# Output steps entered from within the last tile, with 4 of 8 experts in plain float32

## The diff under test

The number of plain experts rises from 3 to 4, and the two halves become one row of 128 steps without a break. The first four spreads wait for single banks instead of for the end of the tile's work; banks are dealt out anew. The residual goes to TensorE straight from `src_all`, within the last tile and at step 34, without the copy. In the last tile the expert sums of pairs 2 and 7 are one reduction each on VectorE. The low parts of Wo's pieces 0 and 1 are formed on VectorE in halves within the last tile; those of pieces 2 to 7 on GpSimd in halves, beside the first half's steps. The last tile's sums, reciprocal and gates become side work of the first steps, and the bias and the tails move to other steps.

```diff
-        DIRECT = 3
-        ORDER = ((0, 3, 4, 1, 5, 6, 2, 7), (3, 0, 4, 5, 1, 6, 7, 2))
+        SUM_ON_DVE = (2, 7)
+        DIRECT = 4
+        ORDER = ((0, 4, 1, 5, 2, 6, 3, 7), (4, 0, 5, 1, 6, 2, 7, 3))
...
-        TAIL_SHIFT = 31
+        TAIL_SHIFT = 27
+        PE_AT = (3, 4, 8, 27, 34)
+        DVE_AT = (3, 14, 18, 22)
+        ACT_AT = (6, 16, 20, 30)
+        ROUND_AT = (9, 16, 26, 34)
+        LOW_AT = (5, 8, 10, 12, 24, 26, 28, 31, 36, 38, 42, 44)
+        BIAS_AT = (50, 52)
...
-        acc = [(ps[:, 0, :], ps[:, 5, :]), (ps[:, 3, :], ps[:, 4, :])]
-        BC = [ps[:, 1, :], ps[:, 6, :], ps[:, 7, :], ps[:, 2, :]]
+        acc = [(ps[:, 6, :], ps[:, 7, :]), (ps[:, 3, :], ps[:, 4, :])]
+        BC = [ps[:, 2, :], ps[:, 0, :], ps[:, 1, :], ps[:, 5, :]]
...
+            def residual(hf):
+                if hf == 0:
+                    pe.wait_ge(xs_x2.sem, xs_x2.at(TILES - 1))
+                for t in range(HT):
+                    pe.matmul(acc[hf][0][:, P * t:P * t + P], src_all[:, HT * hf + t, :], ident, start=(t == 0),
+                              stop=False, skip_group_check=True)
...
                 f_value(i, 15)
+                if i == TILES - 1:
+                    residual(0)
                 f_ptrans(i)
...
             def spread_two(hf, s):
+                if hf == 1 and s < 4:
+                    pe.wait_ge(p_gm.sem, p_gm.at(0, STEPS + s - 2))
...
                 for k in (s, s + 1):
+                    if hf == 0 and k in (1, 2):
+                        pe.wait_ge(f_vg.sem, f_vg.at(TILES - 1, H - 2 + k))
+                    if hf == 0 and k == 3:
+                        pe.wait_ge(f_att.sem, f_att.at(TILES - 1))
...
-            def experts(hf, beside):
-                pe.wait_ge(p_res.sem, p_res.at(hf))
-                for t in range(HT):
-                    pe.matmul(acc[hf][0][:, P * t:P * t + P], z2_t[:, t, :], ident, start=(t == 0), stop=False,
-                              skip_group_check=True)
-                for s in range(0, AHEAD, 2):
-                    spread_two(hf, s)
-                for s in range(STEPS + LATE):
...
+            def experts(beside):
+                for t in range(2 * STEPS + LATE):
+                    ahead, s, late = t + AHEAD, t % STEPS, t - LATE
+                    if t % 2 == 0 and ahead < 2 * STEPS:
+                        if ahead == STEPS:
+                            pe.wait_ge(f_otev.sem, f_otev.at(last))
+                            pe.wait_ge(f_got.sem, f_got.at(last))
+                        spread_two(ahead // STEPS, ahead % STEPS)
+                    if t < 2 * STEPS:
+                        if t < 2 * E and s in (0, 1, 4):
+                            pe.wait_ge(wo_split.sem, {0: 2, 1: 3, 4: 4}[s])
+                        elif t < STEPS and s % (2 * E) == 0:
+                            pe.wait_ge(wo_split_pool.sem, 4 * (s // (2 * E)))
+                        main(t // STEPS, s)
+                    if late >= 0 and not direct(late % STEPS):
+                        low(late // STEPS, late % STEPS)
...
# VectorE
+                if i == TILES - 1 and h % 2 == 1 and h // 2 in SUM_ON_DVE:
+                    dve.wait_ge(f_vg.sem, f_vg.at(i, h + 1))
+                    dve.tensor_reduce(v[:, h - 1:h + 1, 0:HD],
+                                      gy[:, h % 4 - 1:h % 4 + 1, :, :].rearrange("p k e n -> p k n e"), AX_X,
+                                      ALU.add).then_inc(f_esd.sem, 1)
...
-            d_sum(TILES - 1)
-            for k in range(2):
-                wo_low(k)
-            dve.wait_ge(fs_src.sem, fs_src.at(TILES - 1))
-            dve.wait_ge(xs_keep.sem, xs_keep.at(TILES - 1))
-            dve.tensor_copy(z2_t, src_all[:, 0:HT, :]).then_inc(p_res.sem, 1)
-            d_divide(TILES - 1)
-            dve.wait_ge(f_es.sem, f_es.at(TILES - 1))
             experts(0, first_half)
-            dve.tensor_copy(z2_t, src_all[:, HT:2 * HT, :]).then_inc(p_res.sem, 1)
-            tail_take(0)
-            tail_take(1)
-            tail_bias()
-            experts(1, lambda s: early_tails(s, ((0, 5), (1, 9), (2, 25), (3, 29), (4, 30), (5, 31)), tail))
+            experts(1, second_half)
...
# GpSimd
+            def wo_low(k, part):
+                own = slice(DIRECT, MID) if part == 0 else slice(MID, E)
+                pool.wait_ge(wo_rounded.sem, k + 1)
+                pool.tensor_tensor(wo_part[1][:, k, own, :], wo_now[:, k, own, :],
+                                   wo_part[0][:, k, own, :].bitcast(F32), ALU.subtract).then_inc(wo_split_pool.sem, 1)
+            def first_half(s):
+                if s in LOW_AT:
+                    n = LOW_AT.index(s)
+                    wo_low(2 + n // 2, n % 2)
```

More of the change, by code:

```diff
@@ L302, in sum_bank, with last_sum_bank @@
             return ps[:, 2 + a, 0:HP]
+        def last_sum_bank(a):
+            return ps[:, 3 + a, 0:HP]
         def oT_banks(i):
@@ L342, in build @@
         f_y, f_vg, f_es = sem("f_y", H), sem("f_vg", H), sem("f_es", 3 * H // 2)
+        f_esd = sem("f_esd")
+        SUM_ON_DVE = (2, 7)
+        ON_POOL = [pair for pair in range(HP) if pair not in SUM_ON_DVE]
         STEPS = HP * E
-        DIRECT = 3
-        ORDER = ((0, 3, 4, 1, 5, 6, 2, 7), (3, 0, 4, 5, 1, 6, 7, 2))
+        DIRECT = 4
+        ORDER = ((0, 4, 1, 5, 2, 6, 3, 7), (4, 0, 5, 1, 6, 2, 7, 3))
         PER_PAIR = E - DIRECT
@@ L350, in build @@
         VEC_LOADS, FF_LOADS = 2, 2
-        p_res, p_bc, p_gm, p_main = sem("p_res"), sem("p_bc", STEPS), sem("p_gm", STEPS), sem("p_main", STEPS)
-        wo_rounded, wo_split, p_hi = sem("wo_rounded"), sem("wo_split"), sem("p_hi", SPLIT_STEPS)
+        p_bc, p_gm, p_main = sem("p_bc", STEPS), sem("p_gm", STEPS), sem("p_main", STEPS)
+        wo_rounded, wo_split, wo_split_pool, p_hi = sem("wo_rounded"), sem("wo_split"), sem("wo_split_pool"), sem("p_hi", SPLIT_STEPS)
         p_lo, p_low = sem("p_lo", SPLIT_STEPS), sem("p_low", SPLIT_STEPS)
         WO_PIECES = H // 2
-        TAIL_SHIFT = 31
+        TAIL_SHIFT = 27
         AHEAD = 4
+        MID = (DIRECT + E + 1) // 2
+        PE_AT = (3, 4, 8, 27, 34)
[4 more added lines that the diff above has]
+        BIAS_AT = (50, 52)
         def early_tails(s, at, tail):
@@ L398, in build @@
                    for w in (wo_hi, wo_lo)]
-        g_ring = [gy[:, k, :, :].rearrange("p e n -> p (e n)") for k in range(4)]
-        g_ring += [x_att[:, 8 * k:8 * k + 8, :].rearrange("p h s -> p (h s)") for k in range(RING - 4)]
+        g_ring = [x_att[:, 8 * k:8 * k + 8, :].rearrange("p h s -> p (h s)") for k in range(RING - 4)]
+        g_ring += [gy[:, k, :, :].rearrange("p e n -> p (e n)") for k in range(4)]
         wo_now = big_w[:, :, :].rearrange("p (a b) n -> p a (b n)", b=2).rearrange("p a (e n) -> p a e n", e=E)
         LAST_SPLIT = max(s for s in range(STEPS) if not direct(s))
-        acc = [(ps[:, 0, :], ps[:, 5, :]), (ps[:, 3, :], ps[:, 4, :])]
-        BC = [ps[:, 1, :], ps[:, 6, :], ps[:, 7, :], ps[:, 2, :]]
+        acc = [(ps[:, 6, :], ps[:, 7, :]), (ps[:, 3, :], ps[:, 4, :])]
+        BC = [ps[:, 2, :], ps[:, 0, :], ps[:, 1, :], ps[:, 5, :]]
         def tail_banks(n):
-            a, h0, h1 = (1, 6, 7) if n == QUARTERS - 1 else (0, 5, 2) if n == QUARTERS - 2 else (0, 5, 5)
+            a, h0, h1 = (0, 1, 5) if n == QUARTERS - 1 else (6, 7, 2) if n == QUARTERS - 2 else (6, 7, 7)
             return ps[:, a, 0:QTOK], [ps[:, h0, 0:QTOK], ps[:, h1, 0:QTOK]]
@@ L627, in d_values @@
                     pe.wait_ge(f_att.sem, f_att.at(i))
-                    pe.wait_ge(f_es.sem, f_es.at(i))
+                    if i == TILES - 1:
+                        pe.wait_ge(f_es.sem, f_es.at(i, 3 * len(ON_POOL)))
+                        pe.wait_ge(f_esd.sem, len(SUM_ON_DVE))
+                    else:
+                        pe.wait_ge(f_es.sem, f_es.at(i))
                     if not (isinstance(i, int) and i == TILES - 1):
@@ L647, in d_sums @@
                 pe.wait_ge(f_add.sem, f_add.at(i))
+                if i == TILES - 1:
+                    pe.wait_ge(f_otev.sem, f_otev.at(i))
                 if not (isinstance(i, int) and i == TILES - 1):
@@ L653, in d_sums @@
                     for b in range(2):
-                        mm = pe.matmul(sum_bank(a)[SEQ * b:SEQ * b + SEQ, :], ident[own, own], by_batch[own, b, :],
+                        bank = last_sum_bank(a) if i == TILES - 1 else sum_bank(a)
+                        mm = pe.matmul(bank[SEQ * b:SEQ * b + SEQ, :], ident[own, own], by_batch[own, b, :],
                                        start=True, stop=True)
@@ L768, in main @@
                     pe.wait_ge(p_gm.sem, p_gm.at(hf, s + 1))
-                    by_head(hf, wo_now[:, hp, e, :], g_ring[s % RING], s == 0).then_inc(p_main.sem, 1)
+                    by_head(hf, wo_now[:, hp, e, :], g_ring[(STEPS * hf + s) % RING], s == 0).then_inc(p_main.sem, 1)
                 else:
@@ L783, in low @@
                         last_pass=(s == LAST_SPLIT)).then_inc(p_low.sem, 1)
```

(137 more changed lines are left out.)

2 lines of the change are left out of this document (1 added, 1 removed).

## What the kernel has to compute

```python
q = _rope(jnp.einsum('bsd,hdp->bhsp', x, Wq))          # 16 heads, P = 64
k = _rope(jnp.einsum('bsd,hdp->bhsp', x, Wk))
gv = _gate(x, Wsel_v)                                  # top 2 of 8 experts
v = jnp.einsum('bsd,bhse,hedp->bhsp', x, gv, Wv)
att = softmax(jnp.einsum('bhsp,bhtp->bhst', q, k) / np.sqrt(P))
o = jnp.einsum('bhst,bhtp->bhsp', att, v)
go = _gate(x, Wsel_o)
src2 = jnp.einsum('bhsp,bhse,hepd->bsd', o, go, Wo)
src = _ln(src + src2, ln1_g, ln1_b)
src = src + relu(src @ W1 + b1) @ W2 + b2
x = x + _ln(src, ln2_g, ln2_b)
```

## Where the time went without the edit

| | us |
|---|---|
| median of 3 runs (456.28 to 457.69) | 457.46 |
| profiled execution, its own time | 456.96 |
| profiled execution, span of the core | 455.2 |
| TensorE (PE) busy in the span | 402.5 (88%) |
| VectorE (DVE) busy | 346.8 (76%) |
| GpSimd (POOL) busy | 323.2 (71%) |
| ScalarE (ACT) busy | 215.6 (47%) |

### Profiler output for the unedited kernel

One profiled execution on the slowest core, in us unless ns is written; L12 is line 12 of the kernel. 1 busy time (PEld: TensorE's weight loads), 2 busy tenths in 40 slices (PEclk: granted clock), 3 DMA queues, 4 the chain that ended last, 5 costly groups with the idle time before them and its releaser, 6 DMA issues.

```text
span 455.2 us, 9398 instructions
## 1 busy us (share of the span) xinstructions
PE 402.5 (88%) x3624; PEld 279.4 (61%) x3624; DVE 346.8 (76%) x654; ACT 215.6 (47%) x550; POOL 323.2 (71%) x383
## 2 busy tenths in 40 slices
PE   0883799999999999999998998499989799999965
PEld 0673368778787787886876676265545454554533
DVE  2534879888998898889989976759997784784743
ACT  1276345648466566474565435335534244253321
POOL 4134467878688788787888989559979495796721
PEclk9999979999999999999999999789999999999989
DMA  8900000000000000000020046100000000000000
GB/s 297 370 2 1 1 1 1 1 1 1 2 2 1 1 1 2 3 1 1 3 93 1 1 135 183 55 1 3 0 1 0 1 3 0 6 7 2 1 12 23
DMA packets 5308, 13.94 MB, mean 31 GB/s; under 512 B 784, under 2 KB 1936, under 8 KB 5264
## 3 DMA queue, kind: packets, MB, share of 16 engines
q1 hardware_dynamic: 5264, 13.35, 8.6%
HBM read 12.83 MB, written 0.52 MB: 29 GB/s over the span
## 4 chain that ended last, share of the span: by engine, by line
PE 64%; POOL 13%; DVE 10%; issue 7%; ACT 5%; DMA 1%; DVEq 0%; SPq 0%; POOLq 0%; ACTq 0%
PE ps L759 13%; PE ps L567 6%; PE ps L568 5%; PE ps L569 5%; POOL g_lo L1629 5%; PE ps L550 5%; PE ps L485 4%; PE ps L638 3%; POOL gy L1563 3%; PE ps L599 3%; PE ps L519 3%; PE ps L575 3%; PE ps L751 2%; PE ps L831 2%; PE ps L507 2%
## 5 line engine op out<-in xcount | busy, mean ns | idle before, releaser
L1260 DVE TENSOR_TENSOR gy<-ps,gate 128x512 f32<-128x512 f32 x128 | 84.8, 684 | 15.1 <-PE ps L569 7.9
L1563 POOL TENSOR_TENSOR gy<-gy 128x512 f32<-128x512 f32 x64 | 84.6, 1322 | 11.2 <-DVE gy L1260 11.2
L1629 POOL TENSOR_TENSOR g_lo<-gy,g_hi 128x512 fp32r<-128x512 f32 x52 | 69.0, 1349 | 22.8 <-ACT g_hi L1097 21.9
L1488 DVE TENSOR_TENSOR gy<-ps,oT_all 128x512 f32<-128x512 f32 x88 | 56.4, 681 | 22.0 <-PE ps L751 21.6
L567 PE MATMUL ps<-wv_hi,srcT_hi 128*128 128x512 f32 x128 | 59.5, 465 | 4.3 <-DVE gy L1260 3.3
L1097 ACT ACTIVATE g_hi<-gy 128x512 fp32r<-128x512 f32 x52 | 32.4, 630 | 51.3 <-DVE gy L1488 44.5
L1565 POOL TENSOR_TENSOR gy<-gy 128x256 f32<-128x256 f32 x64 | 49.1, 767 | 5.0
L568 PE MATMUL ps<-wv_lo,srcT_hi 128*128 128x512 f32 x128 | 51.5, 402 | 0.0
L569 PE MATMUL ps<-wv_hi,srcT_lo 128*128 128x512 f32 x128 | 51.4, 402 | 0.0
L759 PE MATMUL ps<-g_lo,wo_hi 64*128 64x512 f32 x160 | 49.7, 621 | 0.0
L1629 POOL TENSOR_TENSOR g_lo<-x_att,g_hi 128x512 fp32r<-128x512 f32 x28 | 36.2, 1301 | 12.4 <-ACT g_hi L1097 12.1
(11 more groups left out here) (205 smaller groups left out, 854.7 us busy)
## 6 DMA issues: line engine op xcount, KB each, us to landing
oT_all<-in_Wv SPq DMA_DIRECT2D x8, 512.0 KB, 11.1
big_w<-in_Wo SPq DMA_DIRECT2D x8, 512.0 KB, 3.7
x_all<-in_x SPq DMA_DIRECT2D x1, 512.0 KB, 3.5
c_all<-in_ctx SPq DMA_DIRECT2D x1, 512.0 KB, 4.5
gy<-in_mask SPq DMA_DIRECT2D x1, 512.0 KB, 5.9
Wq_sb<-in_Wq SPq DMA_DIRECT2D x1, 512.0 KB, 6.9
Wk_sb<-in_Wk SPq DMA_DIRECT2D x1, 512.0 KB, 7.7
late_w<-in_const_sel SPq DMA_DIRECT2D x1, 512.0 KB, 3.5
```

The source lines that it names most:

```text
L1260: dve.tensor_tensor(gy[:, h % 4], Y[h % 2].rearrange("p (e n) -> p e n", e=E), gate[:, i % 2, 0, h, :].unsqueeze(2).broadcast_to([P, E, HD ...
L1488: dve.tensor_tensor(g_ring[s % RING], BC[s % 4], oT_all[:, 2 * quad + pair, hf * HTOK:(hf + 1) * HTOK], ALU.mult).then_inc(p_gm.sem, 1)
L1563: pool.tensor_tensor(g[:, :, 0:4, :], g[:, :, 0:4, :], g[:, :, 4:8, :], ALU.add).then_inc(f_es.sem, 1)
L1629: pool.tensor_tensor(g_lo[:, q % 4, :], g_ring[s % RING], g_hi[:, q % 4, :].bitcast(F32), ALU.subtract).then_inc(p_lo.sem, 1)
```

## Measured

Faster: a run takes 2.4% less time than it did.

The changed kernel takes 446.25 us (median of 4 runs, 445.08 to 446.98) against 457.38 us for the kernel before: ratio 0.9759, 95% interval 0.9731 to 0.9786, about 11 us less. The profiled executions' spans are 445.2 and 455.2 us.

A forecast was written before the change was run, and what follows sets the result against it. The kernel was taken as bound by a handover (VectorE works alone, TensorE waits), then by a pipeline, much of it GpSimd's chain. Gains of 7 + 3.5 + 3.5 = 14, less 1, gave 13 us: 444.5 us, between 439 and 451.

The forecast's parts named there:

- The entry: Between last tile and first step: last tile ends 1 to 2 us sooner, spreads start near 285 instead of 292, 7 us gained.
- The boundary: Between the two halves: the residual, copy and bias in front of the second half move beside other work, 3.5 us gained.
- The first half's pace: First half's steps: GpSimd at 52 us no longer the limit, TensorE's 62 us floor comes through, 3.5 us gained on 65.6.
- The price of a plain step: TensorE's steps: a pair of one plain and one split step takes 1.55 us plus a spread of 0.23, 57 us per half.
- its account of how the change could end slower: First half: half pieces cost GpSimd 1.5 us each, TensorE waits, plain steps cost more than split ones; about 460 us.
- the forecast allowed 1 us: First half: new waits on Wo's pieces take 1 us off the summed gain.
- The second half and the last 20 us: Second half already at TensorE's floor, so no gain counted there, and none in the last 20 us.

## Looking back

### Why the prediction was right, and which of its terms were not

**The cause.** The gain of 11 us (10 us between the two profiled spans) is the closing of two gaps in TensorE's row of steps. At the entry, VectorE's row sums, low parts of Wo, copy and reciprocal and TensorE's residual stood between the last tile and step 0; step 0 now starts 5.9 us earlier, 7.1 by step 16. Between the halves stood the residual, two copies out of the banks and the bias; step 64 is ahead by 4.2 us more than step 56 was. With the entry alone put back the kernel lost 6.8 us; with the boundary alone put back it lost 2.5 us by the medians, and in the trace the gap of 4.24 us was open again. With the other two parts of the change undone together (three plain experts, Wo's low parts on VectorE) it took 444.5 us, no slower than the full change.

**The entry, forecast at 7 us: right in sum, wrong in one part.** The forecast had the first spread at 285 us instead of 292; it came at 285.5 instead of 292.1. But it had the last tile ending 1 to 2 us sooner because GpSimd lost two expert sums, and the tile ended 0.1 us sooner. The two reductions took VectorE 1.9 and 2.0 us, not 1.2, and VectorE got three half pieces of Wo beside them; with the sums back on GpSimd the time was the same within its uncertainty (1.1 us slower), and step 0 came 0.65 us earlier. That the sum came out at 7.1 us by step 16 is in part luck: the last 1.2 us go with the clock, which the forecast read but did not price, and no run varied the clock alone. Behind TensorE's long wait the kernel before was granted 0.50 from 290 to 295 us and 0.54 from 295 to 300, the changed one 0.74 and 1.00. These are mixtures of the two levels, 1.2 and 2.4 GHz; the kernel before ran nearly all of that stretch at the lower. Its windows (length; busy us and instructions of TensorE, its weight loads, VectorE, ScalarE, GpSimd; granted clock, DMA share, GB/s):

```profile
284.00:290.00 6.00, 1.13 (x16) 0.83 (x14) 5.98 (x7) 2.27 (x3) 5.69 (x6) 0.94 0.40 132
290.00:295.00 5.00, 3.90 (x16) 2.64 (x18) 2.52 (x5) 0.91 (x2) 0.33 (x2) 0.50 0.00 0
```

The Trainium skill's page "TensorE: Matmul & The Clock Gate" states, in its part on the HAM clock gate, that the array falls to its lower clock after it was idle; the trace agrees, with 0.50 behind a stretch (284 to 290 us) in which TensorE was busy for 1.13 of 6 us.

**The boundary, forecast at 3.5 us: right, with a part of it paid elsewhere.** The gap closed by 4.2 us in the trace. The residual's matmuls that stood in it now stand at step 34 and cost 1.28 us there (with the boundary put back, steps 32 to 40 were shorter by that), so 2.9 us are net.

**The first half's pace, forecast at 3.5 us of gain: wrong, and this is the step that failed.** The forecast took the first half for bound by GpSimd, since the chain of waits of the kernel before shows GpSimd's subtractions in turn with "issue" from 300 to 333 us, and expected TensorE's floor to come through once 8 subtractions were gone from each half:

```profile
306.32 1.35 POOL g_lo L1629
307.85 0.58 POOL g_lo L1629
308.43 1.13 issue
```

But in the kernel before TensorE was already at its floor there: it was busy for 10.00 of 10 us in the windows from 310 to 320 and from 320 to 330 us, and steps 16 to 32 took 13.97 us, as good as the 13.93 of the quiet steps 40 to 56. The chain names one of several engines that were abreast. From step 16 to 56 only one stall of 1.65 us, between steps 32 and 40, was there to gain, and it was VectorE's: a low part of Wo, 0.81 us at best, lasted 3.91 us, until 0.68 us after the last of three subtractions that GpSimd ran without a pause. That stall is gone in the changed kernel, but from step 16 to 56 it lost 0.8 us all the same: 1.28 us for the second residual, 0.8 for the four plain experts' slower steps and 0.4 for other work of the last tile moved there, against the 1.65. Four plain experts alone, put into the kernel before, made it 2.7 us slower.

**The price of a plain step was left out of the sum.** The forecast priced a pair of one plain and one split step at 1.78 us, which is what it takes, but put nothing into its sum for the difference to the mix that it replaces; only its account of how the change could end slower named one. Sixteen steps with four plain experts take 14.26 us, with three 13.93: 0.16 us for each step turned plain, 2.6 us over the 16 of them. By the records of TensorE every pair of steps is then 10 matmuls, against 10 or 12 before, and yet it is slower: a plain step and the one pair of matmuls behind it take 1.09 us until the next pair starts (344.01 to 345.10 us in the kernel before), while pairs of split steps start 0.23 us apart, three to a step.

**What four plain experts are for.** They free GpSimd for the half pieces of Wo, and in the changed kernel's profile TensorE never waits for those (the forecast allowed 1 us). With three plain experts and the half pieces still on GpSimd the kernel took 5.0 us more. In the trace GpSimd was late with one piece (2.3 us), and VectorE was held up beside its unbroken subtractions: the addition of the bias lasted 4.38 us instead of 0.68, TensorE stood idle, and the clock fell to a mean of 0.83 over ten microseconds (3.7 us). Moving the half pieces to VectorE cost nothing that the runs resolve, and then three plain experts do as well. The Trainium skill's "GPSIMD Engine Reference" calls that engine, in its opening, the wrong choice for ordinary elementwise arithmetic, "where the Vector engine is roughly 2× faster". The runs agree in direction: a half piece of 128x256 took GpSimd 0.75 us and VectorE 0.41 at best, but up to 1.23 us where a subtraction on GpSimd was already running.

**The second half and the last 20 us, forecast at nothing: right in sum.** The lead was 10.5 us at step 64 and 10.6 at the last step. Eight steps turned plain should have cost 1.3 us there, so something gave that much back; the tail then took 0.6 us of the lead. Neither was looked into.

**What stays open.** How much of each median is the clock behind the entry: kernels with the same or nearly the same entry were granted 0.74 to 1.00 from 290 to 295 us in their profiles, worth up to 1.6 us, so differences below 2 us between these variants are not settled by their medians.

### What to carry to other kernels

Where several engines run abreast, the chain of waits names one of them, and relieving it may buy nothing: look in the windows whether the engine with the highest floor is already full, and time a fixed number of steps in a quiet stretch before and after. Gaps in the busiest engine's row, at a stage's entry and between equal halves, are worth closing: here some 6 and 3 us net, and a slower clock behind them. Work that leaves a gap has to be done somewhere else, so count its price there. When work is moved from one engine to another, price it in the new access pattern, see whether the receiving engine's deadline (here the start of a row of pairs) still holds, and whether a third engine is held up beside it.

### What the hardware showed that was not expected

- A reduction of 128x1024 float32 on VectorE took 1.21 us with the summed elements next to each other and 1.93 to 2.01 us over experts that lie 64 elements apart, with 128 results instead of 16; which of the two costs it was not separated. Groups of the changed kernel:

```profile
L1330 DVE TENSOR_REDUCE f_sum<-p_f 128x16 f32<-128x1024 f32 x8 | 9.6, 1206 | 0.0
...
L1312 DVE TENSOR_REDUCE v<-gy 128x128 f32<-128x1024 f32 x2 | 3.9, 1969 | 0.1
```

- VectorE's additions and subtractions with both inputs in SBUF were held up by GpSimd. One that started with no GpSimd instruction running took 0.41 us (128x256), 0.68 (128x512) or 0.82 (128x640). One that started well within a GpSimd addition or subtraction ended later, mostly 0.3 to 0.7 us after that instruction, by its size, and then the next instruction of GpSimd was the longer one (1.88 us instead of 1.30 at 317.64 us in the kernel before). Twice VectorE was held through several of them in a row: 3.91 us for 128x640 in the kernel before (three of them), 4.38 us for 128x512 with three plain experts in the changed kernel (four). The products of the steps, which read one input from TensorE's banks, showed nothing of this: all 128 of each of these two kernels took 0.63 to 0.69 us.
- Kernels with the same or nearly the same entry got different clocks behind it, from 290 to 295 us: 0.74 in the changed kernel's profile, 1.00 with the boundary put back and 1.00 with the sums on GpSimd. TensorE had been busy before that for 4.16 of 6 us (284 to 290) in the first and 4.17 in the second.
